# Summed query heads: four products of two heads by token tile, between the value heads, in place of two products of four heads

## The edit

The summed query product is cut into four pairs of heads (256 columns) instead of two blocks of four. A pair takes its token tiles one after another, all 32 chunks for a tile, two tiles in one PSUM bank, and so holds four banks (2 to 5) and 16 loads of weights in two ring slots. The order on TensorE is now: value heads 0 to 3, pair 0, value heads 4 and 5, pair 1, value heads 6 and 7, pair 2, four units, pair 3. VectorE's sums, evictions and units, ScalarE's evictions and stores, and the layout of the query weights in DRAM follow this order. The key product keeps its form.

```diff
@@ -24,8 +24,8 @@
 NPRE = 2
 G0, G1, G2 = 44, 12, 10
 NBUF = 4
-KB = (2, 3, 4, 5, 6, 7, 0, 1)
-QB = (2, 3, 4, 5, 0, 1, 6, 7)
+VB = (2, 4, 6, 0, 6, 0, 6, 0)
+QB = 2
 QSCALE = float(np.float32(1.0) / np.float32(np.sqrt(np.float32(128.0))))
 EPS = 1e-5
 
@@ -258,8 +258,8 @@
                     sy.dma_start(out=scr_y[u], in_=jb[k % NBUF][:]).then_inc(s_js[k % NBUF], 16)
 
             def s_side(hh):
-                for tt in range(hh // 2, hh // 2 + 1):
-                    sy.wait_ge(s_qkst[tt % 4], 16 * ((24 + tt) // 4 + 1))
+                sy.wait_ge(s_qkst[hh // 4], 128)
+                sy.wait_ge(s_qkst[hh // 2 % 4], 64)
                 if hh == 0:
                     sy.wait_ge(s_qsum, 64)
                 if hh >= 2:
...
@@ -400,13 +397,15 @@
             def value_head(j):
                 t.wait_ge(s_w[j % 4], 32 if j < 4 else 48)
                 for half in range(2):
-                    b = (2 + 2 * (j % 4) + half) % 8
+                    b = VB[j] + half
                     if j == 3:
                         t.wait_ge(s_xaev, 1 + half)
                     elif j < 3:
                         t.wait_ge(s_kqev, 9 + b)
+                    elif j == 4:
+                        t.wait_ge(s_vev, 5 + half)
                     else:
-                        t.wait_ge(s_kqev, 17 + KB.index(b))
+                        t.wait_ge(s_vev, 2 * (j - 2) + 1 + half)
                     for c in range(CH):
                         mm = t.matmul(bank(b), ring[j % 4][:, c * P:(c + 1) * P],
                                       xnT[:, c * TPC + half * 512:c * TPC + (half + 1) * 512],
@@ -422,8 +421,6 @@
                         t.wait_ge(s_vev, 13 + u)
                     else:
                         t.wait_ge(s_fev, u - 1)
-                    if u == 2 * NPRE or u == 2 * NPRE + 1:
-                        t.wait_ge(s_kqev, 31 + half)
                 if i < CH:
                     t.matmul(bank(6 + half), ring[h % 3][:, i * P:(i + 1) * P],
                              xnT[:, i * TPC + half * 512:i * TPC + (half + 1) * 512],
@@ -434,31 +431,38 @@
                     t.matmul(bank(6 + half), brow[:, h * P:(h + 1) * P],
                              xaT[:, half * 512:(half + 1) * 512], start=False, stop=True).then_inc(s_fu, 1)
 
+            def query_pair(sb):
+
+                for pr in range(4):
+                    if sb == 0:
+                        t.wait_ge(s_vev, pr + 1)
+                    else:
+                        t.wait_ge(s_kqev, 16 + 4 * (sb - 1) + pr + 1)
+                    for side in range(2):
+                        tt = 2 * pr + side
+                        for c in range(CH):
+                            if tt == 0 and c % 16 == 0:
+                                t.wait_ge(s_qsum, 16 * sb + 8 * (c // 16 + 1))
+                            at = (c // 2 % 8) * 512 + (c % 2) * 256
+                            mm = t.matmul(bank(QB + pr)[:, side * 256:side * 256 + 256],
+                                          xnT[:, c * TPC + tt * P:c * TPC + (tt + 1) * P],
+                                          ring[4 + 2 * (sb % 2) + c // 16][:, at:at + 256],
+                                          start=(c == 0), stop=(c == CH - 1))
+                    mm.then_inc(s_kq, 1)
+
             for j in range(4):
                 value_head(j)
-
-            for s in range(4):
-                t.wait_ge(s_qsum, 8 * (s + 1))
-                for tt in range(NT):
-                    if s == 0:
-                        t.wait_ge(s_vev, tt + 1)
-                    token_tile(s, tt, KB[tt], False)
-            for j in range(4, 8):
-                value_head(j)
+            query_pair(0)
+            value_head(4)
+            value_head(5)
+            query_pair(1)
+            value_head(6)
+            value_head(7)
+            query_pair(2)
             for u in range(2 * NPRE):
                 for i in range(33):
                     ff_matmul(u, i)
-
-            for s in range(4):
-                t.wait_ge(s_qsum, 32 + 8 * (s + 1))
-                for tt in range(NT):
-                    if s == 0 and tt < 4:
-                        t.wait_ge(s_vev, 9 + tt)
-                    elif s == 0 and tt < 6:
-                        t.wait_ge(s_vev, 15 + tt - 4)
-                    elif s == 0:
-                        t.wait_ge(s_fev, 2 * NPRE - 7 + tt)
-                    token_tile(s, tt, QB[tt], True)
+            query_pair(3)
 
 
             ff = iter([(u, i) for u in range(2 * NPRE, 64) for i in range(33)])
@@ -478,7 +482,8 @@
                         t.wait_ge(s_ql[hh % 2], 16 * (hh // 2 + 1))
                         t.wait_ge(s_kB, hh + 1)
                     if n == 0:
-                        t.wait_ge(s_kqev, 30)
+                        t.wait_ge(s_vev, 16)
+                        t.wait_ge(s_kqev, 32)
                     elif n > LAG:
                         t.wait_ge(s_exp, n - LAG)
                     else:
@@ -541,11 +546,16 @@
             a.dma_start(out=bsel[:], in_=bsel_d).then_inc(s_small, 16)
 
             def kq_store(e):
-                tt, b = e % 8, (e // 8) % 2
-                dst = scr_k if e < 16 else scr_q
                 a.wait_ge(s_kqev, e + 1)
-                a.dma_start(out=dst[tt * P:(tt + 1) * P, 4 * b:4 * b + 4, :],
-                            in_=qkv[e % 4][:].rearrange("p (j d) -> p j d", j=4)).then_inc(s_qkst[e % 4], 16)
+                if e < 16:
+                    tt, b = e % 8, e // 8
+                    a.dma_start(out=scr_k[tt * P:(tt + 1) * P, 4 * b:4 * b + 4, :],
+                                in_=qkv[e % 4][:].rearrange("p (j d) -> p j d", j=4)).then_inc(s_qkst[e % 4], 16)
+                else:
+                    pr, sb = e % 4, (e - 16) // 4
+                    a.dma_start(out=scr_q[pr * 256:(pr + 1) * 256, 2 * sb:2 * sb + 2, :]
+                                .rearrange("(s p) j d -> p s (j d)", s=2),
+                                in_=qkv[e % 4][:].rearrange("p (s w) -> p s w", s=2)).then_inc(s_qkst[e % 4], 16)
 
             for tt in range(NT):
                 a.wait_ge(s_x[tt % 3], 16 * (tt // 3 + 1))
@@ -587,15 +597,19 @@
                         a.wait_ge(s_small, 96)
                     a.wait_ge(s_v, 2 * j + half + 1)
                     dst = vall[:, half * 512 * 9:(half + 1) * 512 * 9].rearrange("p (t n) -> p t n", n=9)[:, :, j]
-                    a.activation(dst, bank((2 + 2 * (j % 4) + half) % 8), AF.Identity,
+                    a.activation(dst, bank(VB[j] + half), AF.Identity,
                                  bias=bv[:, j:j + 1]).then_inc(s_vev, 1)
 
             for j in range(4):
                 value_evac(j)
-            for e in range(16, 24):
+            for e in range(16, 20):
                 kq_store(e)
-            for j in range(4, 8):
-                value_evac(j)
+            value_evac(4)
+            value_evac(5)
+            for e in range(20, 24):
+                kq_store(e)
+            value_evac(6)
+            value_evac(7)
             for k in range(4):
                 a.dma_start(out=jb[k][:], in_=xr_d[k]).then_inc(s_jl[k], 16)
             for e in range(24, 32):
@@ -616,15 +630,8 @@
             v.memset(ones[:], 1.0).then_inc(s_const, 1)
 
             def kq_evac(e):
-                tt, b = e % 8, (e // 8) % 2
-                if e < 8:
-                    src = bank(4 + tt % 4)
-                elif e < 16:
-                    src = bank(tt)
-                elif e < 24:
-                    src = bank(KB[tt])
-                else:
-                    src = bank(QB[tt])
+                tt, b = e % 8, e // 8
+                src = bank(4 + tt % 4 if e < 8 else tt if e < 16 else QB + e % 4)
                 if e == 0:
                     v.wait_ge(s_bk, 16)
                 if e == 16:
@@ -632,8 +639,14 @@
                 if e >= 4:
                     v.wait_ge(s_qkst[e % 4], 16 * (e // 4))
                 v.wait_ge(s_kq, e + 1)
-                bias = (bkb if e < 16 else bqb)[:, b * 512:(b + 1) * 512]
-                v.tensor_tensor(qkv[e % 4][:], src, bias, ALU.add).then_inc(s_kqev, 1)
+                if e < 16:
+                    v.tensor_tensor(qkv[e % 4][:], src, bkb[:, b * 512:(b + 1) * 512], ALU.add).then_inc(s_kqev, 1)
+                else:
+                    sb = (e - 16) // 4
+                    v.tensor_tensor(qkv[e % 4][:].rearrange("p (s w) -> p s w", s=2),
+                                    src.rearrange("p (s w) -> p s w", s=2),
+                                    bqb[:, sb * 256:(sb + 1) * 256].unsqueeze(1).broadcast_to([P, 2, 256]),
+                                    ALU.add).then_inc(s_kqev, 1)
 
             for tt in range(NT):
                 v.wait_ge(s_x[tt % 3], 16 * (tt // 3 + 1))
@@ -684,10 +697,8 @@
                     v.wait_ge(s_pw, 4 + s)
                 elif q < 32 and c == 0:
                     v.wait_ge(s_kq, 16)
-                elif c == 0 and s < 3:
-                    v.wait_ge(s_pw, 7 + s)
```

(32 more changed lines are left out.)

## The program it belongs to

```python
xn = layernorm(x)                                   # x: 2 x 4096 x 4096, no affine part
q = einsum('bse,edh->bsdh', xn, Wq) + bq            # 32 heads of 128
k = einsum('bse,edh->bsdh', xn, Wk) + bk            # 8 heads, each repeated 4 times
v = einsum('bse,edh->bsdh', xn, Wv) + bv            # 8 heads, each repeated 4 times
scores = einsum('bsdh,bseh->bsde', q, k) / sqrt(128)   # 128 x 128 for each token
att = einsum('bsde,bseh->bsdh', softmax(scores), v)
y = xn @ weight.T + bias + lora(xn)                 # 4096 -> 4096, rank 16, adapter by batch
out = x + att.reshape(x.shape) + y
```

## The kernel as it stood

| what | value |
|---|---|
| time, median of the runs | 1117.34 us |
| lowest | 1115.4 us |
| profiled execution, its own time | 1110.74 us |
| its span (first to last instruction, slowest core) | 1109.2 us |
| spans of the cores | 1098.6 to 1109.2 us |
| granted TensorE clock, by core | 0.938 to 0.945 |
| TensorE matmul busy | 941.8 us, 85% |
| VectorE busy | 534.0 us, 48% |
| ScalarE busy | 213.0 us, 19% |
| HBM | 225.57 MB read, 32.51 MB written, 233 GB/s over the span |
| chain that ended last | PE 44%, DMA 30%, of which the loads of query weights 18% |

### Profiler output for the unedited kernel

How to read it: one execution, slowest core, us unless ns; L and a number is a source line. 1 busy time by engine, 2 the same in 40 slices (tenths; PEclk the granted TensorE clock), 3 DMA queues, 4 the chain that set the end, 5 groups by cost and what they waited for, 6 DMA issues and landing times.

```text
span 1109.2 us, 15074 instructions; the slowest of 8 cores (1098.6 to 1109.2 us)
## 1 busy us (share of the span) xinstructions
PE 941.8 (85%) x5768; PEld 416.6 (38%) x5768; DVE 534.0 (48%) x731; ACT 213.0 (19%) x137; POOL 27.8 (3%) x56
## 2 busy tenths in 40 slices
PE   1317989799996993899999999999998889997586
PEld 1104544344442441344444444444433334443232
DVE  2036542353355433502567767676776686322233
ACT  2015630013100330000002232232222223230000
POOL 2000010000000000000000000000000000000000
PEclk9658999999998997899999999999999999999889
DMA  9989679979999799802566465464777684647766
GB/s 244 223 142 129 200 203 205 266 248 258 269 317 336 220 262 302 287 26 67 122 154 147 121 127 145 104 154 110 158 203 187 160 209 111 143 99 197 206 201 208
DMA packets 89638, 207.13 MB, mean 187 GB/s; under 512 B 41824, under 2 KB 45920, under 8 KB 73952
## 3 DMA queue, kind: packets, MB, share of 16 engines
q1 hardware_dynamic: 74688, 146.82, 41.7%
q0 software_dynamic: 7360, 51.94, 27.4%
q10 hardware_dynamic: 7520, 7.41, 3.0%
HBM read 225.57 MB, written 32.51 MB: 233 GB/s over the span
## 4 chain that ended last, share of the span: by engine, by line
PE 44%; DMA 30%; DVE 12%; issue 8%; another core or an unknown queue 5%; ACT 1%; SPq 1%; DVEq 0%; ACTq 0%
PE pb L428 26%; DMA stage<-wq 18%; DMA jb<-xr 5%; DMA jb<-scr_y 4%; PE pb L371 3%; PE sc L371 3%; PE pb L362 3%; PE pb L525 2%; DVE bst L643 2%; DVE mbuf L796 2%; PE sc L510 2%; DVE jb L714 2%; PE sc L488 2%; DVE w L692 1%
## 5 line engine op out<-in xcount | busy, mean ns | idle before, releaser
L428 PE MATMUL pb<-xnT,w 128*128 128x512 bf16 x2048 | 482.1, 386 | 47.6 <-DVE jb L714 47.6
L428 PEld LDWEIGHTS pb<-xnT,w 128*128 128x128 bf16 x2048 | 192.1, 99 | 284.1 <-issue 80.9
L610 ACT ACTIVATE ex<-sc 128x2048 bf16<-128x2048 f32 x64 | 120.1, 1877 | 461.8 <-PE sc L514 457.6
L796 DVE TENSOR_REDUCE mbuf<-sc 128x16 bf16<-128x2048 f32 x64 | 146.3, 2286 | 88.0 <-PE sc L488 88.0
L678 DVE TENSOR_TENSOR stage<-stage 128x1024 f32<-128x1024 f32 x64 | 78.0, 1223 | 149.1 <-DMA stage<-wq 149.1
L371 PE MATMUL sc<-w,xnT 128*128 128x512 bf16 x384 | 85.8, 379 | 1.7 <-DVE w L692 1.7
L371 PE MATMUL pb<-w,xnT 128*128 128x512 bf16 x384 | 85.5, 379 | 0.0
L362 PE MATMUL pb<-w,xnT 128*128 128x512 bf16 x256 | 64.8, 415 | 22.2 <-DMA w<-wall 22.2
L714 DVE SCALAR_TENSOR_TENSOR jb<-pb,fb_sb,jb 128x512 f32<-128x512 f32 x64 | 47.8, 747 | 51.3 <-DMA jb<-xr 31.0
L352 PE MATMUL sc<-ident_sb,xn 128*128 128x128 bf16 x256 | 21.5, 260 | 52.3 <-ACT xn L565 47.1
L411 PE MATMUL sc<-xnT,w 128*128 128x512 bf16 x256 | 57.4, 386 | 8.9 <-DVE qkev L636 8.9
(11 more groups left out here) (56 smaller groups left out, 475.4 us busy)
## 6 DMA issues: line engine op xcount, KB each, us to landing
stage<-wq SPq DMA_DIRECT2D x64, 1024.0 KB, 9.8
w<-wall POOLq DMA_DIRECT2D x48, 1024.0 KB, 9.8
out<-jb SPq DMA_DIRECT2D x64, 256.0 KB, 2.6
jb<-xr SPq DMA_DIRECT2D x60, 256.0 KB, 4.5
xt<-x_in SPq DMA_DIRECT2D x7, 2048.0 KB, 25.6
scr_y<-jb SPq DMA_DIRECT2D x44, 256.0 KB, 5.8
jb<-scr_y SPq DMA_DIRECT2D x44, 256.0 KB, 4.0
scr_k<-qkev ACTq DMA_DIRECT2D x16, 128.0 KB, 9.8
```

The lines of the kernel that those rows point to most:

```text
L428: t.matmul(bank(6 + half), ring[h % 3][:, i * P:(i + 1) * P], xnT[:, i * TPC + half * 512:i * TPC + (half + 1) * 512], start=(i == 0), sto ...
L610: a.activation(ex[b % 2][:], sc[:], AF.Exp, scale=QSCALE).then_inc(s_exp, 1)
L796: v.reduce_max(mbuf[tile % 2][:].rearrange("p (g i u) -> p i g u", g=4, i=8)[:, n % 8], sc[:].rearrange("p (g u e) -> p g u e", g=4, u=4), ...
```

## On the chip

New time over old: 0.984, so faster.

| | before | with the change |
|---|---|---|
| time, median | 1116.37 us | 1092.82 us |
| range of the undisturbed runs | 1104.71 to 1117.34 us | 1089.52 to 1098.7 us |
| ratio of the time to the time before, 95% interval | | 0.984 (0.9801 to 0.9878) |
| span of the profiled execution, slowest core | 1109.2 us | 1091.3 us |
| spans of the cores | 1098.6 to 1109.2 us | 1071.4 to 1091.3 us |

Taken again later, beside the experiments on one chip, the change had the ratio 0.9798 (0.9748 to 0.9848). It is faster by 1.6 to 2%, some 18 to 23 us where 28 were forecast. One run of the kernel before (1189.76 us) fell in a slow state of the chip: it counts in the median above, but not in the ratios, which compare undisturbed runs alone.

A forecast was written before the change was run, and what follows sets the result against it. Query product's end was bounded by weights (465.3 + 27.7 = 493 us, less some us) and TensorE's work (486.4 us); 491 us was taken, 29 us earlier. For the kernel, 1117.3 - 28 gave 1089 us, range 1079 to 1103.

The forecast's parts named there:

- The case held likeliest: Whole kernel: more than 2% faster, chance 0.70, against 0.26 for within 2% and 0.04 for slower.
- The main cause: Query product behind the last weights: one pair, 27.7 us, stands there instead of half of the product.
- TensorE's waits of 8.95 and 22.76 us: TensorE before the query product's end: value heads and units fill these gaps; its work alone would end at 486.4 us.
- the price of the narrow matmuls: Query product on TensorE: 512 more, shorter matmuls cost 1 to 3 us, included in the 491 us.
- The feared way to a slower kernel: Query product: exposed weight loads, 30 ns on 1024 matmuls, plus a new eviction wait give about 1119 us; slower 0.04.
- the end of the weights: VectorE's last weight sum at 465.3 us, plus one pair of 27.7 us, bounds the query product's end at 493 us.
- less some us: Deduction from the 493 us weights bound, if VectorE's 6.29 us store wait no longer halts the loads.
- the stages behind: Stages after the query product: the same chain, so they shift by what is won.

## Afterwards

### Why the prediction was right in its mechanism and high in its gain

The prediction was 1089 us, 28 us less, with chances of 0.70 for more than 2%, 0.26 for within 2% and 0.04 for slower. The kernel took 1092.82 us, ratio 0.984, inside the range of 1079 to 1103 us; 18 us are gained by that ratio and 23 us by the one taken later (0.9798), where 28 were forecast. The case held likeliest, more than 2% faster, is not shown: the first interval (0.9801 to 0.9878) lies within 2%, the second crosses that line. That the time itself was missed by only 4 us is luck in part. The forecast was taken off 1117.3 us, while the three undisturbed runs of the kernel before took 1112.5 us on average; 28 us off that would have been 1084.5 us.

**The main cause.** The weights of the summed query heads are the last data to arrive in this stage, and the kernel cannot go on before the product that follows them. The change cut that product from two pairs' work to one: from the last weight sum to the end of the query product it is 54.5 us before and 28.3 us after (means of eight cores), 26 us less, while the last sum itself stayed at 460 to 461 us. With the same narrow pairs left where the blocks stood it is 53 us, and that kernel's ratio is 0.9966. So it is the place in the order that pays; the narrow form serves it, since a pair needs half of a block's weights and four PSUM banks instead of eight. TensorE's waits of 8.95 and 22.76 us, gone after the change, are no second gain: they were filled with the work that stood behind the last sum.

**Right: the price of the narrow matmuls.** 1 to 3 us were allowed for 1024 matmuls of 256 columns. They took 109 ns each against 216 ns for 512 columns, some 1.3 us for the whole query product. The feared way to a slower kernel, weight loads exposed beside the short matmuls, did not come.

**Wrong in size: the end of the weights.** The sum took the last weight sum of the slowest core, 465.3 us, as a bound that could only move earlier, by "some us", since a 6.3 us wait for a store would go. The store wait did go, but VectorE got a new one: it evicts pair 2 and the units in a fixed order between weight sums, and waited 11.6 us for TensorE there on the slowest core, 9 to 15 us by core, where the store waits had been 6 to 8 us. On the slowest core the DMA engines fell to 0.72 meanwhile. The mean of the cores did not move (460.4 to 460.7 us), and on the slowest core the last sum ended at 470.6 us. With the pairs left in place, where such waits came to 1.4 to 3.5 us by core, the mean did come earlier, to 454.2 us; with the sums spread between the evictions and units of the change it came to 454.8 us and the DMA engines stayed full. The term that failed is thus "less some us": what the rest of VectorE's in-order list would wait for, in the new order of TensorE, was not asked.

**A term that the prediction left out: what else is being loaded.** On every core the change issues the fifth load of dense weights 5 to 11 us ahead of the end of the last weight sum; before, the fifth was issued as the last sum ended, under 2 us ahead. An estimate from the page of the kernel before, whose lines are below: the queue of these loads took 27.4% of the 16 DMA engines' time in 1109.2 us for 48 loads, some 6 us for each.

```profile
span 1109.2 us, 15074 instructions; the slowest of 8 cores (1098.6 to 1109.2 us)
...
q0 software_dynamic: 7360, 51.94, 27.4%
...
w<-wall POOLq DMA_DIRECT2D x48, 1024.0 KB, 9.8
```

So this load, too, can have taken up part of what the store wait gave back; no run takes out just this one. Holding the dense layer's loads from the third head on, three loads, until the query weights were summed brought the last sum from 460.2 to 450.2 us and the ratio from 0.9798 to 0.9675. The arrival of the weights is thus set by shared DMA time and by VectorE's waits together, not by one of them.

**Wrong in size: the stages behind.** They were taken to shift whole. As the mean of the cores they took 588.5 us before, 593.8 us in the profile of the change and 591.0 us when it was taken again. With the pairs left in place they took 591.2 us, so the added time seems to go with the pairs and not with the new order; there is one trace of the kernel before. TensorE's waits for VectorE in that part are 38.5 us before, 41.3 us after and 39.7 us taken again (means of the cores), which is about half of what was added. No run isolates these 2.5 to 5 us; their cause stays open.

As means of the cores the account is then: 26.2 us won behind the weights, nothing at the last sum where some 2 us were counted on, 5.3 us lost in later stages, which is 20.7 us of span (1103.4 to 1082.7). On the slowest cores of the two profiled executions it reads: 26.2 us won (54.5 to 28.3), 5.3 us lost as the last sum moved from 465.3 to 470.6 us, 3 us lost in later stages (589.4 to 592.4), which is 17.9 us of span (1109.2 to 1091.3).

### What to carry to other kernels

Where a stage is fed by loads, ask what work can only start after the last load, and make that piece small: cut the product along its outputs, so that a piece needs few of the loads (a cut along its contraction was not run), and put work whose data is already there in front. Then go through every in-order engine on the feeding path once more with the new order, because an eviction or a unit placed between two sums stops the loads behind it. And look at what shares the DMA engines with the critical load: a prefetch that is not needed yet can simply wait.

### What the runs showed of the hardware that was not expected

A wait of a few us cost TensorE more than its length. Busy times by stretch of the change's slowest core, around its last wait:

```profile
464.00:470.75 6.75, 0.00 (x0) 0.03 (x1) 4.39 (x6) 0.00 (x0) 0.00 (x0) 0.77 1.02 302
470.75:474.00 3.25, 3.25 (x16) 2.26 (x17) 0.52 (x1) 0.00 (x0) 0.00 (x0) 0.50 0.64 163
...
478.00:498.90 20.90, 20.88 (x192) 18.66 (x191) 2.08 (x3) 0.00 (x0) 0.00 (x0) 1.00 0.23 57
```

After 6.77 us without a matmul the granted clock is 0.50 (1.2 GHz) in the next 3.25 us and 1.00 (2.4 GHz) in the later stretch: the 112 matmuls behind the wait took 14.15 us, and the same 112 took 12.39 us where the wait had been 0.31 us (the kernel with dense loads held back). That adds 1.8 us to the 6.8.

Neighbouring cores lie further apart. In both traces of the change, of each two cores 0 and 1, 2 and 3, 4 and 5, 6 and 7, one ends its weight sums 10 to 15 us after the other (core 4 at 470.6 us and core 5 at 457.4 us, for one), with either of the two ahead; in the one trace of before it was 3 to 6 us. Over all undisturbed runs the spans of two neighbours differ by 6 us on average before and by 10 us with the change. The slowest core sets the time, but it lies no further from the mean of the cores than before (8.3 us before, 8.7 us after), so the growth is not what hid part of the gain. What makes the gap was not tried.
